# Two DRAM clears moved within the programs, and the second phase's expert outputs weighted and summed by TensorE

## The diff under test

The clear of `expert_rows` is still issued by ScalarE, but after the four sigmoids of the first layer and a wait for the load of `router`, the last of SyncE's input loads. The clear of the later part of `expert_y` goes from SyncE's program to ScalarE's, behind the last evacuation of the first half's dense experts. For tiles 4 to 7 ScalarE builds 32 diagonal matrices (the identity times a token's weight) in `gu_w`, whose slots of expert rows are spent by then, after its last store. TensorE multiplies each gathered tile by its diagonal and accumulates the eight of a tile in a bank of its own, and VectorE adds each bank to `x3` in one instruction, four in all in place of 32.

```diff
--- before.py
+++ after.py
@@ -219,6 +219,7 @@
         h1_t = flat(up0)[0:I1, 2 * CAP:4 * CAP].rearrange("p (n c) -> p n c", n=2)
         picked = h0_t[:].rearrange("p n i t -> p (n i t)").rearrange("p (k n) -> p k n", k=TOP_K_EXPERTS)
         gathered = flat(work).rearrange("p (n d) -> p n d", n=G_RING)
+        late_diag = x_home.rearrange("p (n q) -> p n q", q=P)
         late_homes = [flat(t).rearrange("p (n d) -> p n d", n=G_RING) for t in (x_rows, sim, xn, pen)]
         over_home, cut = flat(xn_t), [0]
 
@@ -271,6 +272,7 @@
         gather_landed = [sem(f"gather_landed{n}") for n in range(G_RING)]
         late_landed = [sem(f"late_landed{n}") for n in range(TOP_K_EXPERTS - 1 + HT)]
         pick_pairs_ready, last_turned, last_found, last_row = sem("pick_pairs_ready"), sem("last_turned"), sem("last_found"), sem("last_row")
+        late_diag_ready, late_summed = sem("late_diag_ready"), sem("late_summed")
         pairs_ready, y_done = sem("pairs_ready"), sem("y_done")
         stored = sem("stored")
 
@@ -384,6 +386,7 @@
             return eng.value_load(over_list[0:1, n, bass.ds(j, 1)], min_val=0, max_val=most)
 
         OVER_XT, OVER_Y, OVER_GU = 6, 6, 7
+        LATE_BANKS = (0, 1, 6, 7)
 
         def pick_of(n):
 
@@ -461,9 +464,6 @@
             emptied(sp, F_SCORE[B - 1])
             for p in range(3, 7):
                 load_weights(p)
-            sp.wait_ge(rows_ready, 1)
-            later_y = y_dram[Y_MAIN:].rearrange("(e p h) d -> p e (h d)", p=CAP, h=2)
-            sp.dma_start(later_y, empty_rows[0:CAP].rearrange("p (a n) -> p a n", a=1).to_broadcast(list(later_y.shape))).then_inc(y_cleared, 16)
             sp.wait_ge(var_ready, layernorm_count(1, B - 1))
             for p in range(7, 13):
                 load_weights(p)
@@ -497,9 +497,8 @@
                     load_weights(p)
                 sp.wait_ge(y_landed[q % Y_RING], 16 * (q // Y_RING + 1))
                 sp.sem_inc(y_done, 1)
-            for n in [HT * TOP_K_EXPERTS - HT + t for t in range(HT)] + [PICKS - HT + t for t in range(HT)]:
-                t = pick_of(n)[0]
-                sp.wait_ge(summed, n + 1)
+            for t in range(NT):
+                sp.wait_ge(summed, HT * (TOP_K_EXPERTS - 1) + t + 1)
                 sp.dma_start(out_f[:, t], x3[:, t]).then_inc(stored, 16)
             sp.wait_ge(stored, 16 * NT)
             sp.wait_ge(over_x, total_over * 16 + 16)
@@ -903,6 +902,14 @@
                 if u + 2 < UNITS:
                     transpose_slots(u + 2)
             down1(UNITS - 1)
+            for n in range(PICKS // 2):
+                t, k = pick_of(PICKS // 2 + n)
+                pe.wait_ge(late_diag_ready, n + 1)
+                pe.wait_ge(late_sem(k, t), 16 if k == 0 else 16 * HT)
+                last = pe.matmul(psum[:, LATE_BANKS[t - HT], 0:D], late_diag[:, n], late_homes[n // G_RING][:, n % G_RING],
+                                 start=k == TOP_K_EXPERTS - 1, stop=k == 0)
+                if k == 0:
+                    last.then_inc(late_summed, 1)
 
         @block.scalar
         def _(act):
@@ -926,10 +933,15 @@
                 filled(fill[b])
                 act.mul(dst[:, span(b)].rearrange("p h s -> p (h s)"), bank(fill[b]), scale).then_inc(evac["act"], 1)
 
-            act.wait_ge(rows_ready, 1)
-            by_pair = rows_dram[0:NR * REGION].rearrange("(e r) d -> e (r d)", e=PAIRS)
-            act.dma_start(by_pair[:, 0:2 * CAP * D].rearrange("e (p n) -> p e n", p=CAP),
-                          empty_rows[0:CAP].rearrange("p (a n) -> p a n", a=1).to_broadcast([CAP, PAIRS, 2 * D])).then_inc(rows_cleared, 16)
+            def clear_rows():
+                act.wait_ge(rows_ready, 1)
+                by_pair = rows_dram[0:NR * REGION].rearrange("(e r) d -> e (r d)", e=PAIRS)
+                act.dma_start(by_pair[:, 0:2 * CAP * D].rearrange("e (p n) -> p e n", p=CAP),
+                              empty_rows[0:CAP].rearrange("p (a n) -> p a n", a=1).to_broadcast([CAP, PAIRS, 2 * D])).then_inc(rows_cleared, 16)
+
+            def clear_later_y():
+                later_y = y_dram[Y_MAIN:].rearrange("(e p h) d -> p e (h d)", p=CAP, h=2)
+                act.dma_start(later_y, empty_rows[0:CAP].rearrange("p (a n) -> p a n", a=1).to_broadcast(list(later_y.shape))).then_inc(y_cleared, 16)
 
             copy_ctx(0)
             copy_projection(0, 0)
@@ -946,6 +958,8 @@
             for b in range(B):
                 emptied(act, F_SIM[b])
                 act.activation(adj[:, span(b)], sim[:, span(b)], ACT.Sigmoid).then_inc(sig_ready, 1)
+            act.wait_ge(ld["router"], 16)
+            clear_rows()
             act.wait_ge(ld["bias"], 32)
             for w in (2, 3):
                 for half in range(2):
@@ -1017,6 +1031,7 @@
                 if q:
                     evacuate_down(q - 1)
             evacuate_down(NE0 - 1)
+            clear_later_y()
             act.preload_act_table(ACT.Exp)
             for b in (2, 3):
                 normalise(1, b)
@@ -1117,6 +1132,11 @@
                     store_y(u // 2 - 1)
             copy_y(UNITS - 1)
             store_y(PAIRS - 1)
+            act.wait_ge(xt_filled, UNITS)
+            act.wait_ge(gather_at_ready, PHASES)
+            for n in range(PICKS // 2):
+                t, k = pick_of(PICKS // 2 + n)
+                act.activation(late_diag[:, n], ident[:], ACT.Copy, scale=pick_w[:, t, k:k + 1]).then_inc(late_diag_ready, 1)
 
         @block.vector
         def _(dve):
@@ -1426,14 +1446,6 @@
             FIND_FROM = PAIRS_FROM + 3 * B
             FIND_STEPS = 5 * HT + 5
 
-            def add_late_pick(n):
-                t, k = pick_of(n)
-                m = n - PICKS // 2
-                dve.wait_ge(late_sem(k, t), 16 if k == 0 else 16 * HT)
-                need(dve, summed, n - HT + 1)
-                dve.scalar_tensor_tensor(out=x3[:, t], in0=late_homes[m // G_RING][:, m % G_RING], scalar=pick_w[:, t, k:k + 1], in1=x3[:, t],
-                                         op0=ALU.mult, op1=ALU.add).then_inc(summed, 1)
-
             dve.wait_ge(h0_ready, 2 * NE0)
             dve.wait_ge(x3_ready, NT)
 
@@ -1479,8 +1491,9 @@
                         find_y_rows(phase, step - 5 * HT)
                 if SUM_FROM <= u < SUM_FROM + PICKS // 2:
                     add_pick(u - SUM_FROM)
-            for n in range(PICKS // 2, PICKS):
-                add_late_pick(n)
+            for t in range(HT, NT):
+                dve.wait_ge(late_summed, t - HT + 1)
+                dve.tensor_tensor(x3[:, t], psum[:, LATE_BANKS[t - HT], 0:D], x3[:, t], ALU.add).then_inc(summed, 1)
 
 
 
```

## The program it belongs to

```python
sim = einsum(Q, K) / (sqrt(d) * H)                   # 4 x 256 x 256
threshold = top_k(sim, 76)[0][..., -1:]              # found 8 at a time
A = sigmoid(sim) * (sim >= threshold); A = (A + A.T) * 0.5
x = x + tanh(g_xattn[0]) * ((1 - gamma) * layernorm(x) + gamma * A)
x = x + tanh(g_ffn[0]) * four_dense_experts(layernorm(x))
x = x + tanh(g_xattn[1]) * softmax(mask(scores * layernorm(x)))
# last part, on the layernorm of x, 1024 tokens:
top_vals, top_idx = top_k(softmax(x @ gate_w), 8); top_vals /= sum(top_vals)
h = silu(x @ w_gate[e]) * (x @ w_up[e])              # 64 experts, 256 -> 96
out = sum over the 8 chosen e of top_vals[e] * (h @ w_down[e])
```

## Baseline

| | before |
|---|---|
| median of 3 runs | 388.22 us (387.09 to 390.43) |
| profiled execution, its own time | 387.89 us |
| its span in the trace | 386.1 us |
| busy PE / VectorE / ScalarE / GpSimd | 67% / 65% / 36% / 42% |
| DMA over the span | 102.01 MB, mean 264 GB/s |
| chain that ended last, by engine | PE 39%, DVE 18%, POOL 13%, DMA 12%, issue 9%, SPq 5% |

### Profiler output for the unedited kernel

One profiled execution on the slowest core, in us unless ns is written; L12 is line 12 of the kernel. 1 busy time (PEld: TensorE's weight loads), 2 busy tenths in 40 slices (PEclk: granted clock), 3 DMA queues, 4 the chain that ended last, 5 costly groups with the idle time before them and its releaser, 6 DMA issues.

```text
span 386.1 us, 6769 instructions
## 1 busy us (share of the span) xinstructions
PE 258.4 (67%) x1929; PEld 215.0 (56%) x1929; DVE 250.0 (65%) x902; ACT 138.9 (36%) x395; POOL 162.7 (42%) x193
## 2 busy tenths in 40 slices
PE   1489542871378206665999999969998999993000
PEld 0134331860378205544889898858887888982000
DVE  0077799989893882443668987938775774547141
ACT  1012652442156445310444444414444454442000
POOL 2000662120123577777777100000777744069770
PEclk9999999995669855565999999979999999998555
DMA  8999988999984695348999999925999999945332
GB/s 251 296 333 321 330 272 252 320 338 303 333 284 154 201 324 200 115 149 257 373 387 397 378 332 317 324 74 162 278 315 335 322 334 322 301 143 166 95 101 77
DMA packets 52853, 102.01 MB, mean 264 GB/s; under 512 B 8400, under 2 KB 12336, under 8 KB 52816
## 3 DMA queue, kind: packets, MB, share of 16 engines
q1 hardware_dynamic: 27520, 49.39, 39.6%
q10 hardware_dynamic: 19152, 35.40, 28.5%
q0 software_dynamic: 6144, 16.79, 13.4%
HBM read 51.91 MB, written 49.64 MB: 263 GB/s over the span
## 4 chain that ended last, share of the span: by engine, by line
PE 39%; DVE 18%; POOL 13%; DMA 12%; issue 9%; SPq 5%; ACT 2%; POOLq 0%; DVEq 0%; ACTq 0%
PE psum L844 19%; PE psum L852 12%; POOL expert_rows L576 8%; DVE work L1167 6%; DMA gates<-in_L_xattn_gamma_raw 5%; DVE top L1163 5%; PE psum L832 5%; DMA work<-expert_y,gather_at 4%; DVE stats L1138 2%; POOL pen L635 2%; POOL xn L635 2%; SPq L404 1%; SPq L409 1%; DVE adj L1172 1%; PE psum L733 1%
## 5 line engine op out<-in xcount | busy, mean ns | idle before, releaser
L576 POOL DMA_INDIRECT expert_rows<-x_rows,place_at x64 | 62.3, 974 | 23.7 <-issue 23.7
L1068 ACT ACTIVATE up<-psum 96x96 f32<-96x96 f32 x128 | 31.5, 246 | 80.0 <-PE psum L844 78.3
L609 POOL DMA_INDIRECT work<-expert_y,gather_at x32 | 31.0, 968 | 65.9 <-issue 64.3
L1448 DVE TENSOR_TENSOR up<-up,psum 96x96 f32<-96x96 f32 x128 | 32.0, 250 | 38.3 <-ACT up L1068 31.9
L1443 DVE COPY silu<-psum 128x192 f32<-128x192 f32 x128 | 45.6, 357 | 17.2 <-PE psum L832 13.0
L832 PEld LDWEIGHTS psum<-ident,gu_w 96*128 96x128 f32 x256 | 36.7, 145 | 27.8 <-DMA gu_w<-expert_rows 9.5
L844 PE MATMUL psum<-silu,wgu 128*96 128x96 f32 x448 | 51.2, 261 | 0.2 <-DVE silu L1443 0.2
L832 PE MATMUL psum<-ident,gu_w 96*128 96x96 f32 x256 | 43.7, 255 | 9.5 <-DMA gu_w<-expert_rows 8.3
L844 PEld LDWEIGHTS psum<-silu,wgu 128*96 128x96 f32 x448 | 46.6, 177 | 0.9 <-DVE silu L1443 0.5
L852 PE MATMUL psum<-proj_t,up 96*96 96x256 f32 x128 | 38.8, 384 | 0.5 <-DVE up L1448 0.5
L1075 ACT COPY down_w<-psum 96x256 f32<-96x256 f32 x64 | 23.5, 367 | 16.1 <-PE psum L852 16.1
(11 more groups left out here) (229 smaller groups left out, 533.3 us busy)
## 6 DMA issues: line engine op xcount, KB each, us to landing
expert_y<-empty_rows SPq DMA_DIRECT2D x1, 14592.0 KB, 67.7
expert_rows<-empty_rows ACTq DMA_DIRECT2D x1, 12288.0 KB, 64.6
gu_w<-expert_rows ACTq DMA_DIRECT2D x52, 192.0 KB, 8.0
wgu<-in_L_ffn_w_gate_up SPq DMA_DIRECT2D x21, 384.0 KB, 6.6
expert_y<-down_w ACTq DMA_DIRECT2D x32, 192.0 KB, 6.4
proj_t<-in_L_ffn_w_down SPq DMA_DIRECT2D x24, 192.0 KB, 11.0
base<-in_L_ffn_w_gate_up SPq DMA_DIRECT2D x6, 384.0 KB, 9.4
adj<-in_L_ffn_w_gate_up SPq DMA_DIRECT2D x6, 384.0 KB, 5.4
```

Source lines behind the costliest of these rows:

```text
L576: pool.indirect_dma_start(rows_dram, bass.IndirectOffsetOnAxis(ap=place_at[:, t, k:k + 1], axis=0), x_rows[:, t, :], None).then_inc(placed ...
L609: pool.indirect_dma_start(gathered[:, n % G_RING], None, y_dram[0:Y_MAIN + Y_OVER] if t < HT else y_dram, bass.IndirectOffsetOnAxis(ap=gat ...
L1068: act.activation(silu1[:, u % 2], psum[0:I1, 2 + u % 2, 0:CAP], ACT.Silu).then_inc(silu1_ready, 1)
L1448: dve.tensor_tensor(h1_t[:, u % 2], silu1[:, u % 2], psum[0:I1, 2 + u % 2, CAP:2 * CAP], ALU.mult).then_inc(h_ready, 1)
```

## On the chip

Run time went down by 4.3%.

The kernel takes 371.51 us (median, 369.37 to 373.08), against 387.65 us of the kernel before beside it: a ratio of 0.957, 95% interval 0.950 to 0.964. In what follows a median is over all runs of a kernel, and a ratio and its interval over those in the faster of two states.

What follows compares the result with a forecast made beforehand. The prediction took VectorE's chain, held up by input loads, to bound the start and GpSimd's gathers the tail. Sum: 388.2 - 12 (start) + 1 (later landings) + 1 (TensorE's sum) = 378.2 us; predicted 378, range 373 to 384.

Steps and rivals of the forecast that it cites:

- The start: Input loads before VectorE's chain: weight rows at about 6.5 us, rounds 8 us earlier, 4.09 us sigmoid wait gone; 12 us gained.
- The give-back: Scatters beside the later clears: GpSimd's pace holds at 974 ns, last landing 1 to 3 us later; 1 us lost.
- The tail: After the expert loop: GpSimd's gathers set the pace, so taking 28 adds off VectorE takes none off this path.
- The price of TensorE's sum: In the tail: a 384 ns matmul, about double at low clock, plus a weight load and handoff; 1 us more.
- The rival: Deferred clears saturate DMA or block ScalarE at an issue: over 16 us back, about 393 us; slower by over 1%: 0.04.

## Afterwards

### Why the prediction was wrong: right start, a tail read as paced by GpSimd alone

The main cause of the 16.1 us is two separate gains. Moving the first clear out of the start brings VectorE's chain and the first scatter forward by 13.6 us, of which 10.0 are left at the last store of an expert's output. Taking the adds off VectorE in the tail gives another 6.3 us there, because those adds kept GpSimd from issuing a gather. With the clears alone moved the kernel took 379.8 us, with the new tail alone 382.3.

**The start: right, slightly small.** The forecast put the weight rows at 6.5 us and the gain at 12 us. The weight rows arrived at 5.2 instead of 14.4 us, and VectorE's step behind the sigmoid began 13.3 us earlier. The mechanism is as argued: beside the clear an issue of SyncE took 2.3 us, without it 0.6, and the small loads landed in turn. The gain was carried to the first scatter in full (128.76 to 115.12 us). With the second clear left to SyncE the first scatter came at 115.07 us too, so this gain belongs to the first clear.

**The give-back: right kind, too small.** The forecast allowed 1 us for scatters that land later beside the second clear; 3.6 us were given back. GpSimd's pace held, 976 ns a scatter, but the 24th scatter's rows could be loaded only 7.9 us after its issue, against 2.4 before, and the 32nd's 5.9 against 2.9. The second clear, issued at 72.0 us and in flight for 92.9, ended only at 165. Up to the store of the third pair of experts 2.0 us were lost. With the second clear issued earlier by ScalarE, so that it landed 20 us behind the first scatter and not 50, that landing took 2.4 us again and the third pair was stored 3.2 us sooner behind the first scatter. Another 1.6 us was lost later in the loop, around the first phase's gathers; what decides that was not tried.

**The tail: the step that failed.** The forecast said that GpSimd's gathers pace the tail and not VectorE, so that 28 adds fewer on VectorE bring nothing and TensorE's sum costs 1 us: +1. Measured from the last store to the end of the span, the tail shrank from 34.7 to 28.4 us: -6.3. GpSimd does pace it; what was missed is that VectorE set GpSimd's pace. It was written in the timeline before: a gather of 6.75 us between gathers of 0.95, in the very stretch in which VectorE ran 16 multiply-adds without a gap (350.17 to 356.59 us). The prediction priced the last add alone, and read the gathers' pace as GpSimd's own. With 16 such instructions put back, whose results nobody needs, the kernel took 379.4 us and a gather 6.74 us again; with the same 16 reading one input from PSUM it took 372.3 us and every gather beside them 0.95 us. The Trainium skill, SBUF — State Buffer, section "Who interferes with whom", says that a VectorE instruction with two SBUF inputs contends with a GpSimd instruction that reads SBUF, and that one with at most one SBUF input outside the two-port modes does not; the two bursts agree, with 6.74 against 0.95 us.

In the change the four new adds cannot hold a gather in any case: the first begins at 361.53 us, and the last gather was issued by 360.42. So the runs do not show that TensorE's sum is needed for the gain. Adds that stay on VectorE and run behind the last gather, or read one input from PSUM, were not tried.

With the measured terms the forecast's sum is 388.2 - 13.6 + 3.6 - 6.3 = 371.9 us. With the tail left at +1 it would be 379.2, inside the range: the start and the give-back missed by 1.6 and 2.6 us in opposite directions, and it is the tail that carried the time out of the range.

**The price of TensorE's sum: too high.** The forecast doubled a matmul for the low clock and put 1 us in the sum. The granted clock over the tail was 0.90 after, mostly at the upper of its two levels (2.4 GHz); it was 0.54 before, near the lower (1.2 GHz), when TensorE stood idle there. The 128x256 matmuls took 379 ns in the median for three of the four groups and 544 ns for the last, at a granted clock of 0.71, before which TensorE had waited 3.0 us for gathers. From the end of the last gather's issue to VectorE's last end it took 3.1 us instead of 2.8. The low clock that was read off the trace before stood in a stretch without a matmul, and the change puts 64 there.

**The rival** was that the deferred clears saturate the transfers or block an engine at its issue and give back over 16 us. It did not happen, but it was near. With the second clear left to SyncE, behind the late first one, the next weight load took 54.7 us to issue and the kernel 387.95 us; with it issued 32 us earlier by ScalarE, the issue itself held ScalarE for 36.6 us and the kernel took 390.6 us. Either way the whole gain of start and tail was gone, so the first clear's move pays only with the second one at the right place. The change has it where the issue costs 4.6 us, on an engine that issues nothing else until the expert loop. The Trainium skill, DMA: Bandwidth & Descriptors, section "Issuing engines are not separate DMA queues", says that issuing from several engines saves only the sequencer's time to initiate, "which is usually small relative to the DMA itself"; behind a clear of 12 or 15 MB these runs show it at 36.6 and 54.7 us, so here that time is what decides.

### What to carry to other kernels

When an engine paces a stage, look at the spread of its instructions in the timeline, not at their mean: one of 6.75 us among 0.95 us, beside another engine's burst, can be a contention that a change removes; a run with the burst put back, its results unused, tells. A large transfer has two costs beside its bytes, the issues next to it and the issue behind it on its own queue; move it to a queue on which nothing is due for as long as it is in flight, and to a time when a large one ahead of it has nearly landed. When work moves to TensorE in a stage where it was idle, its clock there need not be the one of the trace before (0.54 before, 0.90 after).

### What the runs showed of the hardware that was not expected

- Sixteen VectorE multiply-adds of 128x256 float32 in a row, with two SBUF inputs, hold one indirect gather of GpSimd until they are done (6.67, 6.74 and 6.75 us in three kernels, 0.95 without them); with one input in PSUM they hold none. Short bursts cost little: beside four or five such adds in the tail before, a gather took 1.09 to 1.16 us.
- One DMA issue can hold its engine for tens of microseconds behind a large transfer on the same queue: 54.70 us on SyncE, 36.64 us on ScalarE, 19.53 us on SyncE in the kernel before, against 0.33 to 0.6 us on an empty one. In each the hold ended 12 to 15 us before the transfer ahead landed (144.1 against 155.9 us, 76.3 against 91.1, 122.6 against 135.4); with the new tail alone it was 10 us (126.2 against 135.8).
- While a clear of 12,288 KB issued by ScalarE was in flight, issues of SyncE on its own queue took 1.9 to 2.9 us each, mostly.
